# Eigenvalue search: the product of each row two steps back formed on GpSimd instead of VectorE

## The edit

GpSimd gets a loop of its own over the same passes, runs and steps and writes every `u`, with a new semaphore `u_rows`. It waits for `scaled` at the start of a run and, from the third step of a run on, for `rows` to show that m(k-2) is written. VectorE's two `tensor_scalar` instructions for `u` go, and its addition waits for `u_rows`. `u` keeps its two buffers.

```diff
--- before.py
+++ after.py
@@ -2566,9 +2566,10 @@
         total = s.ps("total", [P, N])
         sums = s.ps("sums", [P, W])
         turned = s.ps("turned", [P, 2, W])
-        (dve_step, kk_done, coeffs_set, shifts_set, scaled, rows, a_rows, signed, paired, ends_set, ends_turned, fin_set, summed,
-         under_set, total_done) = s.sems("dve_step", "kk_done", "coeffs_set", "shifts_set", "scaled", "rows", "a_rows", "signed",
-                                         "paired", "ends_set", "ends_turned", "fin_set", "summed", "under_set", "total_done")
+        (dve_step, kk_done, coeffs_set, shifts_set, scaled, rows, a_rows, u_rows, signed, paired, ends_set, ends_turned, fin_set,
+         summed, under_set, total_done) = s.sems(
+             "dve_step", "kk_done", "coeffs_set", "shifts_set", "scaled", "rows", "a_rows", "u_rows", "signed",
+             "paired", "ends_set", "ends_turned", "fin_set", "summed", "under_set", "total_done")
         nruns = len(RUNS)
 
         groups = [(c, a, b) for c, n in enumerate(RUNS) for a, b in ((0, CUT), (CUT, n))]
@@ -2582,6 +2583,18 @@
                                allow_small_or_imprecise_dtypes=True).then_inc(kk_done, 1)
                 nc.gpsimd.iota(idx4[:, :], [[H, PER]], base=0, channel_multiplier=0,
                                allow_small_or_imprecise_dtypes=True).then_inc(kk_done, 1)
+
+                pool.wait_ge(coeffs_set, 1)
+                for turn in range(PASSES):
+                    for c, n in enumerate(RUNS):
+                        buf = (turn * nruns + c) % 2
+                        pool.wait_ge(scaled, turn * nruns + c + 1)
+                        for i in range(n):
+                            k = first[c] + i
+                            if i > 1:
+                                pool.wait_ge(rows, turn * (M - 1) + k - 2)
+                            nc.gpsimd.tensor_scalar(u[:, k % 2, :], m[:, buf, i, :], nn[:, k:k + 1], None,
+                                                    ALU.mult).then_inc(u_rows, 1)
 
             @block.scalar
             def _(act):
@@ -2683,7 +2696,6 @@
 
                     for c, n in enumerate(RUNS):
                         buf = (turn * nruns + c) % 2
-                        link.free(ts(u[:, first[c] % 2, :], m[:, buf, 0, :], nn[:, first[c]:first[c] + 1], None, ALU.mult))
                         for i in range(n):
                             k = first[c] + i
                             dve.wait_ge(a_rows, base + k)
@@ -2699,9 +2711,8 @@
                                 dve.wait_ge(signed, groups0 + 1 + covered)
                                 pair(k - LAG)
                             dve.wait_ge(link.sem, link.n)
+                            dve.wait_ge(u_rows, base + k)
                             tt(m[:, buf, i + 2, :], t[:, :], u[:, k % 2, :], ALU.add).then_inc(rows, 1)
-                            if i + 1 < n:
-                                link.free(ts(u[:, (k + 1) % 2, :], m[:, buf, i + 1, :], nn[:, k + 1:k + 2], None, ALU.mult))
                         dve.wait_ge(rows, base + first[c] + n - 1)
                         last = m[:, buf, n:n + 2, :]
                         seeds = m[:, 1 - buf, 0:2, :]
```

## What the kernel has to compute

```python
def _L0_gnn_ref(features, A, W1, b1, W2, b2):
    ...
    L_norm = d_inv_sqrt[:, None] * L * d_inv_sqrt[None, :]
    _, U = jnp.linalg.eigh(L_norm)
    agg = jnp.einsum('mn,bnd->bmd', U.T, features)
    h = jax.nn.relu(agg @ W1 + b1)
    out = h @ W2 + b2
    return jnp.einsum('nm,bmd->bnd', U, out)
```

## Where the time went without the edit

| | before |
|---|---|
| time, median of 3 runs | 6185.93 us (6183.49 to 6186.46) |
| profiled execution, own time | 6183.91 us |
| profiled execution, span | 6182.2 us |
| VectorE busy | 3469.7 us (56%) |
| GpSimd busy | 648.2 us (10%) |
| eigenvalue search, from the first `u` to the last | 1611.4 to 2019.3 us |
| VectorE busy from 1611 to 2023 us (412 us) | 393.69 us |
| GpSimd busy in the same stretch | none |

### Its profile

How to read it: one execution, slowest core, us unless ns; L and a number is a source line. 1 busy time by engine, 2 the same in 40 slices (tenths; PEclk the granted TensorE clock), 3 DMA queues, 4 the chain that set the end, 5 groups by cost and what they waited for, 6 DMA issues and landing times. The chain is left out here.

```text
span 6182.2 us, 72491 instructions
## 1 busy us (share of the span) xinstructions
PE 4213.0 (68%) x19386; PEld 3145.9 (51%) x19386; DVE 3469.7 (56%) x17978; ACT 1678.8 (27%) x3617; POOL 648.2 (10%) x701
## 2 busy tenths in 40 slices
PE   5777754549432000379996557779799889687998
PEld 5666744439311000257774357757644256475776
DVE  6888888998899999542333432243332334424332
ACT  1111111210344100123443312224264235322333
POOL 0000000220000100003551057700000000000000
PEclk9999999999965555678998655579899969886999
DMA  1000000000000000000000121000000000000000
GB/s 59 1 1 1 1 1 18 1 1 0 0 1 1 0 1 0 2 14 1 1 1 2 27 12 9 9 0 0 16 0 1 8 1 0 3 1 14 0 0 27
DMA packets 82403, 36.23 MB, mean 6 GB/s; under 512 B 55932, under 2 KB 77398, under 8 KB 81622
## 3 DMA queue, kind: packets, MB, share of 16 engines
q1 hardware_dynamic: 61398, 29.61, 2.1%
q0 software_dynamic: 20736, 3.70, 0.8%
HBM read 24.85 MB, written 8.42 MB: 5 GB/s over the span
## 5 line engine op out<-in xcount | busy, mean ns | idle before, releaser
L1330 POOL DMA_INDIRECT e_sorted<-top_e_pair,top_e_pos x320 | 307.1, 960 | 1784.6 <-DVE top_e_pos L1206 1004.6
L2335 PE MATMUL l0g_tri_late<-l0g_tri_ya,l0g_tri_Z 128*128 128x2 f32 x762 | 199.8, 355 | 294.0 <-DVE l0g_tri_ya L2170 287.7
L839 PE MATMUL l2g_ls_acc<-l2g_hT,l2g_WihT 128*128 128x512 f32 (+1 forms) x576 | 342.6, 715 | 2.6 <-PEq L558 1.0
L2335 PEld LDWEIGHTS l0g_tri_late<-l0g_tri_ya,l0g_tri_Z 128*128 128x128 f32 x762 | 181.6, 319 | 318.2 <-DVE l0g_tri_ya L2170 311.3
L423 DVE SCALAR_TENSOR_TENSOR top_x<-l3f_e_py,top_gate,top_x 128x128 f32 x512 | 144.2, 344 | 309.0 <-PE l3f_e_py L383 309.0
L423 DVE SCALAR_TENSOR_TENSOR top_x<-l0f_e_py,top_gate,top_x 128x128 f32 x512 | 144.2, 344 | 308.6 <-PE l0f_e_py L383 308.6
L542 PE MATMUL l0g_refz_tp<-top_ident,l0g_V 128*128 128x128 f32 x4 | 1.4, 441 | 463.4 <-PEq L2811 463.3
L1610 POOL DMA_INDIRECT l1f_gas_rs<-l1f_ga_table_s,l1f_ga_slots x320 | 302.8, 946 | 114.0 <-issue 97.2
L2617 PE MATMUL l0g_val_sums<-l0g_val_sg,l0g_val_fold 128*128 128x156 bf16 x381 | 113.1, 312 | 285.6 <-DVE l0g_val_sg L2682 238.7
L383 PEld LDWEIGHTS l3f_e_py<-l3f_l3f_W,l3f_e_h 128*128 128x128 f32 x2048 | 246.3, 192 | 53.5 <-issue 53.5
L383 PEld LDWEIGHTS l0f_e_py<-l0f_l0f_W,l0f_e_h 128*128 128x128 f32 x2048 | 246.3, 192 | 53.5 <-issue 53.5
(11 more groups left out here) (915 smaller groups left out, 10300.1 us busy)
## 6 DMA issues: line engine op xcount, KB each, us to landing
e_sorted<-top_e_pair,top_e_pos POOLq DMA_INDIRECT x320, 2.1
l1f_gas_rs<-l1f_ga_table_s,l1f_ga_slots POOLq DMA_INDIRECT x320, 2.3
out_dram<-top_x SPq DMA_DIRECT2D x2, 2048.0 KB, 12.2
e_rest<-eg_rest SPq DMA_DIRECT2D x1, 2592.0 KB
l1f_ga_rest<-e_rest SPq DMA_DIRECT2D x1, 2592.0 KB, 9.6
eg_rest<-in_L_ffn_edge_index_dram SPq DMA_DIRECT2D x1, 2048.0 KB, 7.8
eg_seen<-in_L_ffn_edge_index_dram SPq DMA_DIRECT2D x1, 2048.0 KB, 12.2
l2f_w<-in_L_ffn_expert_w_dram SPq DMA_DIRECT2D x3, 384.0 KB
```

The costliest lines, as they stand in the source:

```text
L839: last = nc.tensor.matmul(out, WihT[:, p - 1, bass.ts(k, P)], nodes(n, st), start=True, stop=(st == 0))
L1330: nc.gpsimd.indirect_dma_start(out=g.sorted, out_offset=bass.IndirectOffsetOnAxis(ap=g.pos[:, j:j + 1].bitcast(U32), axis=0), in_=g.pair[: ...
L2335: last = nc.tensor.matmul(late[:, 0:2], Z[:, b, h, 1 + 2 * J:2 + 2 * J].to_broadcast([P, P]), ya[:, h, r, :], start=(h == hs[0]), stop=(h ...
```

## Measured

Run time went up by 0.65%.

| | before | after |
|---|---|---|
| time, median of 8 runs | 6185.25 us (6182.86 to 6187.96) | 6226.42 us (6215.92 to 6230.69) |
| ratio to before, 95% interval | | 1.0065 (1.0054 to 1.0076) |
| span of the profiled execution | 6182.2 us | 6230.2 us |
| search, first `t` to last `t` | 407.9 us | 451.6 us |
| one step of the search, median | 0.823 us | 0.939 us |

The kernel became 0.65% slower, about 41 us. The search grew by 43.7 us in the profiled execution; the 4 us that its span grew beyond that lie within the spread of the runs.

A forecast was written before the change was run, and what follows sets the result against it. VectorE was taken to bound the search; a step of 0.72 + 0.26 = 0.98 us, 0.16 more over 381 steps, adds about 61 us, run starts 6: 6186 + 67, about 6253 us. Predicted: 6250 us, range 6190 to 6350.

The forecast's parts named there:

- A conflict of this kind: In each search step, GpSimd's scaling holds off VectorE's two-input SBUF work while it reads, some 0.26 us.
- The size of the conflict: GpSimd's hold on VectorE's two-input work: some 0.26 us once in each search step, making the step 0.98 us.
- a hold might cover a whole scaling: Worse case in the search: VectorE held for GpSimd's whole scaling, step near 1.3 us, time near 6370 us.
- The gain from VectorE's shorter step: Without u on VectorE, a search step could fall to 0.72 us: 0.10 us less, over 381 steps 38 us.
- Run starts: At the 21 run starts the addition waits for GpSimd's first products, some 0.3 us each: 6 us.
- The product's latency and rate: GpSimd's scaling, 0.78 us with handover: latency fits in two steps, rate alone caps the gain at 0.04 us a step.
- The strongest way to the other side: GpSimd's reads fall into VectorE's gap between addition and t; step follows GpSimd's 0.78 us, time near 6175 us.

## Afterwards

### Why the prediction was right in its direction, with three terms mis-sized

**The main cause: GpSimd's read of the row, once in a step, held up VectorE's instructions.** The kernel became 41 us slower and the search 44: its steps after the first of each run, where this read met VectorE, took 32 us more in sum, and the first steps, which had to wait for GpSimd's first product, most of the rest. A conflict of this kind was forecast, and the runs bear it out. With every wait kept but GpSimd filling the tile with zeros, which reads nothing, the step fell from 0.939 to 0.807 us and the kernel took 6182.48 us, 0.13% less than the kernel before beside it; with the product taken away altogether the step was 0.807 us too. So the product cost 0.132 us in a steady step. Of that, 0.115 us lie between the starts of the sign product and of the addition, and 0.025 between those of `t` and the sign product; the addition itself was 0.008 shorter. A product of half the columns cost about half, 0.068 us; memsets of 0.62 us beside each step cost nothing. The Trainium skill, "SBUF — State Buffer", section "Who interferes with whom", says that a VectorE instruction with two SBUF inputs contends with a GpSimd instruction that reads SBUF and not with one that only writes it; these runs agree. The same page of the Trainium skill, section "Summary: rules for kernel authors", says that of such a pair the second to issue fully blocks until the first finishes; here VectorE began all three of its instructions beside one scaling of 0.81 us and lost 0.13 us, so for this pair the measurement decides against it.

All three of VectorE's instructions in a step have two operands in SBUF, and no run tried one with a single operand, or a read by GpSimd of a tile that VectorE does not use. The stage after the search, in the kernel before, suggests, by one occurrence each, that neither is needed for a delay. There a scaling by GpSimd of another tile ran from 2033.79 us for 1.12 us; beside it a two-operand product of 15 columns took 0.42 us (0.166 at the median of its 16 executions), and a scaling by VectorE, of one row by a number for each partition, 0.49 us (0.233 at the median of its 16). The timeline of the kernel before has this second one:

```profile
2034.45 0.49 DVE L2904 TENSOR_SCALAR l0g_vec_last<-top_fidx,l0g_vec_row 128x15 f32<-128x15 f32 x1
```

**The size of the conflict was put too high.** The prediction took 0.26 us from the first of these two, a VectorE product that had started behind a GpSimd scaling of 255 columns, and used it unscaled for 156 columns. Measured were 0.132 us. The run with half the columns shows that the loss went with the columns; 156/255 of 0.26 would have been 0.16. That a hold might cover a whole scaling was put at a step near 1.3 us, though 0.72 us for the step and 0.7 for the scaling, both from the prediction, make 1.4; the step of 0.94 us excludes either.

**The gain from VectorE's shorter step was put too high, and this is the step that failed.** The prediction said that without u, the second product, the step could fall by 0.10 us, as `t` would follow the addition's end after 0.03 us. With u formed by nobody the step fell by 0.016 us only (0.823 to 0.807): `t` started 0.104 us after the addition's end. VectorE's u instruction had filled a gap that was there anyway. The gap is made by a second wait: with the wait for the coefficient row moved elsewhere, `t` started 0.034 us after the addition. In the trace without u, a semaphore instruction of 0.021 us stands on VectorE between the addition and `t`; it holds the wait for the finished row, and `t` itself that for the coefficients. The Trainium skill, "Perfetto Trace Analysis", section "Identifying Dependency Chains", says that instructions which wait on several engines may have semaphore instructions put ahead of them; the trace agrees.

**The two errors offset each other, which is luck.** Forecast were -0.10 + 0.26 = +0.16 us a step; measured were -0.016 + 0.132 = +0.116 in the steady step. In 39 steps, all near the start of a pass, no sign product stands between `t` and the addition. There the step was 0.80 us in the kernel before and after alike, and 0.78 without u: the conflict cost them 0.02 us. So the steps from the second of a run on became 32 us longer in sum.

**Run starts were put too low.** Forecast were 6 us for 21 of them; the first step of a run took 32.8 us in sum after the change and 17.2 before, 15.6 us more. The addition waits there until GpSimd, released together with `t`, has finished its first product; it waited 12.1 us in all. The rescaling between runs and the work between passes gave 4 us back, since no u stands at the head of a run. The sum, 32 + 16 - 4, is the 44 us by which the search grew.

**The product's latency and rate** were said to fit in two steps and to cap the gain. They did fit: beyond the first steps the addition waited for no product. GpSimd's scaling took 0.666 us at its shortest, near the estimate of 0.7, and 0.807 us in the steady step, where it runs beside VectorE's instructions.

**The strongest way to the other side** was that GpSimd's reads fall into VectorE's gap between the addition and `t`. A pattern without loss exists: with the product written to a tile that nobody reads, steps in which GpSimd started with the addition took 0.81 us, and those in which it started with `t` 0.94. In the first kind its instruction of 0.83 us still ran beside the next `t` and sign product, so that its reads fell into the gap is not shown. In the real kernel GpSimd waits for the same finished row as `t`, so both start together, 0.01 us apart, in nearly every step. But even without any conflict the time would have been that without u, some 9 us under before, and the run starts would have taken this back.

### What to carry to other kernels

Moving a small instruction from VectorE to GpSimd pays only if the instruction is on the path: look at what would be left between its neighbours, here a handover of 0.104 us under an instruction that held VectorE for 0.21. If GpSimd reads SBUF beside VectorE, look for a loss: here it was 0.132 us for 156 columns and 0.068 for 78, it came when the same event released both engines, and it was gone where GpSimd began 0.4 us later in the step. Look also at which wait ends last ahead of the instruction that closes a chain, and whether it stands in a semaphore instruction of its own: that cost 0.07 us ahead of `t` and 0.037 ahead of the addition.

### What the runs showed of the hardware that was not expected

- A second wait ahead of an instruction cost 0.07 us of handover, even though it was fulfilled long before: `t` started 0.104 us after the addition's end with it and 0.034 without. Ahead of the addition a further wait cost 0.037 us (0.104 instead of 0.067) where it was that for the coefficient row, and nothing where it was that for GpSimd's tile, filled by a memset. The traces show a difference between these. Where the handover was 0.104 us, the semaphore instruction put in between held the wait that ended last, for VectorE's own instruction just finished; where it stayed at 0.067, it held the early one, for GpSimd's tile, and ran while `t` was still under way. That this is the cause was not tried by itself.
- The same two instruction streams, loosely coupled, ran in either of two patterns for many steps on end, at 0.81 or 0.94 us a step, within one execution.
- GpSimd's scaling of 78 columns took 0.479 us at its shortest and 0.666 for 156: a fixed part of about 0.29 us, an estimate from the two.
